# Other orders of TensorE, VectorE and ScalarE in the token stage and beside the first attention image

## The chip, the cores and the metric

The kernel runs on all 8 cores of one Trainium2 chip. Each core works on 8 of the 64 images and no core waits for another. The metric is the device time of the slowest core, in microseconds, as the median of several runs; one further execution of the same program was taken by the hardware profiler.

## The reference

A small vision tower on 64 images of 224 x 224 pixels: 196 tokens per image, 192 numbers per token, 12 heads of 16. Cut to what matters here, with n an image:

```python
h = patches @ tok_W.T                            # token embedding
h = h + ttt_attention(layernorm(h))              # one inner gradient step per head
#   z = k @ W1 + b1; g = gradient of a layer norm of z against (v - k), times a learned rate
#   W1n = W1 - k.T @ g;  out = proj(q + layernorm(q @ W1n + b1n))
h = h + moe(layernorm(h))                        # 4 experts, the best one per token
#   chosen = one_hot(argmax(x @ router)); y = gelu(x @ w1[e]) @ w2[e] + b2[e], kept where chosen
h = h + causal_attention(layernorm(h))           # rotary positions, a sink column in the softmax
h = h + soft_moe(layernorm(h))                   # 64 experts of 16 slots
#   phi_n = phi * rsqrt(sum(phi ** 2 over experts) + 1e-6)
#   logits = x @ phi_n; softmax over tokens fills the slots, softmax over slots mixes them back
```

## The kernel before, in words

Everything is float32 but for one mask. A core treats its 8 images one after the other; the 196 tokens of an image are two tiles (t = 0, 1) of 98 rows. Each engine has its own program, an order written out by hand; engines wait for one another on semaphores that count up, and within an engine the order of the program is the order of execution. A wait in one engine's program therefore holds up all that is queued behind it there.

The token stage (`token_stages`) is a pipeline over images. In step s the engines work on three of them: f = s (embedding, layer norm, the projections to z, k and rate), m = s - 1 (gradient, new weights W1n, zbar, its layer norm, the output) and n = s - 2 (the choice of an expert and the experts). `body(f, m, n)` of each engine lists one step, so step 0 has only f, step 1 has f and m, and steps 2 to 7 all three.

The parts of TensorE's step, in order before: project_q (L480), embed (L440), m_turn_x (L531 to L533), hidden (L545 for the pairs of half rows, K=64; L551 for the blocks, K=128), router (L566, L569), gradient (L490), skip_out (L513, L514), zbar (L500), turn_x (the transposes of L91), last_hidden (pair 2 by L545, blocks 4 and 5 by L551), turn_chosen (L586), project_z (L456), bias (L594), outputs(n, 0) (whole blocks L608, K=128; shared ones L613, K=64), turn_zb (L91), project_out (L522), outputs(n, 1), project_kl (L456).

A second chain runs beside it. After the gradient VectorE makes w_1n (L918 to L925), TensorE makes zbar from it (into the bank GB), ScalarE squares it (L752), VectorE makes the variance (L858, L860), POOL takes the root of 24 numbers per row (L348, `zbar_root`), VectorE multiplies (normalise_zbar, L936, gives zb), TensorE turns zb, ScalarE copies zbT (L757), and project_out needs that copy. VectorE also reads the router's logits (L965), chooses an expert per token (L971 to L981, nine small operations that depend on one another), and adds bias and experts (L988, L998). add_bias and the four add_expert each raise `y_used`, `Y_USES` = 5 per image; hidden(n) and outputs(n, 1) wait for it, as they write the banks that these read.

In steps 1 to 4 VectorE has an extra piece each, `attention.prepare` (the table `PIECES`): piece 0 (L1371 to L1379) prepares weights of the attention, piece 1 (L1384, L1387) sums the squares of phi and adds epsilon, pieces 2 and 3 (L1392) scale the two halves of phi by the roots that POOL made in between.

Behind the last step the engines work through a joint, also written out by hand, in which the token stage's last two images (`before` = 6 and `last` = 7) interleave with the attention's image 0 (`att`): fold_shift, turn_x (L91), project_v and project_qk (L1501), rotate_terms (L1914, L1916) and rotate_sums (L1926), turn_qk and turn_last_qk (L1526), copies of qkT by ScalarE (L1778) and VectorE (L1951, L1958), four groups of scores (L1558, mask L1562), peaks (L1934, L1937), exponentials (L1791), turn_scores (L1571), copies of weightsT by ScalarE (L1800) and VectorE (L1945, weightsT_last), values (L1588, L1589). scores(0, g) waits for both copies of group g - 1. ScalarE alternates there between the exponentials of the attention and the gelus of the experts, which need different tables. For the last image out_bank is GB, not KL. After turn_x(2) the joint ends and the attention's own loop, `att.body(m)` for m = 1 to 7, begins.

## Time and profile before

| what | value |
|---|---|
| three runs | 767.18, 770.45, 766.79 us, median 767.18 |
| the profiled execution | 771.66 us, of which 769.4 us are the span of core 7, the slowest |
| spans of cores 0 to 7 | 763.5, 757.0, 757.4, 751.4, 763.2, 758.0, 764.0, 769.4 us |
| mean granted clock of TensorE, core 7 | 0.925 |
| busy on core 7, share of the span | TensorE matmul 90%, weight load 77%, VectorE 60%, ScalarE 41%, POOL 23% |
| the chain that ended last, by engine | TensorE 72%, VectorE 14%, DMA 5%, ScalarE 4% |

In rows of the profile PE is TensorE's matmul, PEld its weight load, DVE VectorE, ACT ScalarE, POOL GpSimd, and L456 is line 456 of the kernel. A row of the timeline merges neighbouring instructions of one form (x8: eight of them; a float32 matmul counts as several); the bracket at its end is the engine's idle time just before and what ended it. The granted clock is 1.00 at 2.4 GHz and 0.50 at 1.2 GHz, and a value between is a mean over a stretch. All rows are of core 7 where no other is named.

### The profile page before, as it was taken

The page shows a single profiled execution, that of the slowest core. Times are in us where ns is not written, and L with a number is a line of the kernel's source. Part 1 is how long each engine was busy: PE and PEld are TensorE (multiplying, and loading weights), DVE is VectorE, ACT ScalarE, POOL GpSimd, SP SyncE. Part 2 cuts the span into 40 slices and gives each one's busy share as a digit, 9 for nine tenths or more (in the row PEclk, how much of TensorE's full clock was granted, in tenths as well). Part 3 has the DMA queues.
Part 4 walks back from the last instruction along what each step waited for, and adds up shares of the span by engine and source line. Part 5 has one row for each costly group of instructions (what it writes and reads, how often), then busy time and mean ns, then how long its engine had stood idle before and what let it go on. Part 6 is the DMA issues. An engine that isn't in the chain of part 4 may idle for free.

```text
span 769.4 us, 13605 instructions; the slowest of 8 cores (751.4 to 769.4 us)
## 1 busy us (share of the span) xinstructions
PE 695.7 (90%) x5160; PEld 589.5 (77%) x5160; DVE 457.9 (60%) x1419; ACT 314.8 (41%) x878; POOL 174.0 (23%) x174
## 2 busy tenths in 40 slices
PE   4687999999997889999999999988879989999995
PEld 3456677877776657788887787776769989999995
DVE  4347367776685254788888889768543323333326
ACT  1114143343432423656667675665433332232311
POOL 2352545555522000011111111111100111011112
PEclk9858599999998576999999999999869999999999
DMA  9100000000000046001101010110675999999522
GB/s 226 40 1 12 0 12 12 12 1 1 1 1 1 0 117 202 1 3 42 42 2 42 2 43 2 42 42 1 175 196 152 262 279 319 290 294 302 115 62 63
DMA packets 44888, 65.59 MB, mean 85 GB/s; under 512 B 2640, under 2 KB 35190, under 8 KB 44503
## 3 DMA queue, kind: packets, MB, share of 16 engines
q1 hardware_dynamic: 35240, 58.28, 26.4%
q10 hardware_dynamic: 9584, 6.45, 4.2%
q8 instruction: 41, 0.67, 0.4%
q14 instruction: 23, 0.19, 0.1%
HBM read 50.93 MB, written 7.50 MB: 76 GB/s over the span
## 4 chain that ended last, share of the span: by engine, by line
PE 72%; DVE 14%; DMA 5%; ACT 4%; issue 2%; POOL 2%; SPq 0%; POOLq 0%; ACTq 0%; DVEq 0%
PE psum L2370 7%; PE psum L2379 6%; PE psum L456 5%; PE psum L2339 5%; PE psum L1645 5%; PE psum L1501 4%; PE psum L1691 4%; DMA expw_x<-slots 3%; PE psum L608 3%; PE psum L2345 3%; PE psum L1571 3%; PE psum L551 2%; PE psum L1558 2%; PE psum L522 2%; ACT ad_weights L1791 2%
## 5 line engine op out<-in xcount | busy, mean ns | idle before, releaser
L2448 ACT ACTIVATE exp_hid<-psum,expw_vectors 128x128 f32<-128x128 f32 x192 | 51.7, 401 | 110.7 <-PE psum L2345 110.6
L1791 ACT ACTIVATE ad_weights<-psum,ad_npk 98x98 f32<-98x98 f32 x192 | 56.4, 399 | 33.3 <-DVE ad_npk L1937 33.2
L1447 POOL TENSOR_TENSOR ad_s_rstd<-ad_s_veps,ad_mhalf 128x2 f32<-128x2 f32 x32 | 22.6, 706 | 177.5 <-DVE ad_s_veps L2031 177.5
L2303 POOL TENSOR_TENSOR exp_y_tile<-exp_y_tile,exp_b 128x768 f32<-128x768 f32 x14 | 23.2, 1677 | 156.2 <-DMA exp_y_tile<-exp_y 156.2
L2488 DVE COPY exp_y<-psum 128x384 f32<-128x384 f32 x32 | 17.9, 558 | 60.6 <-PE psum L2370 60.6
L1645 PE MATMUL psum<-ad_d_xnT,ad_phi 96*128 96x196 f32 x256 | 51.0, 345 | 0.6 <-ACT ad_d_xnT L1818 0.6
L1691 PE MATMUL psum<-ad_d_xn,ad_d_weights 98*128 98x193 f32 x256 | 49.9, 338 | 1.6 <-ACT ad_slot_in L1838 1.6
L456 PE MATMUL psum<-tm_w_in,tm_xnT 96*98 96x384 f32 (+3 forms) x128 | 44.7, 504 | 3.3 <-DVEq L1067 2.1
L348 POOL TENSOR_TENSOR tm_zrstd<-tm_zvar,tm_mhalf 98x24 f32<-98x24 f32 x8 | 34.7, 4343 | 54.0 <-DVE tm_zvar L860 54.0
L2379 PE MATMUL psum<-exp_y_tile,mix_weights 128*98 128x193 f32 x256 | 46.3, 330 | 0.7 <-DVE exp_acc L2505 0.7
L1691 PEld LDWEIGHTS psum<-ad_d_xn,ad_d_weights 98*128 98x128 f32 x256 | 42.5, 193 | 5.7 <-issue 4.4
L2370 PE MATMUL psum<-expw_w,exp_hid 128*128 128x192 f32 x264 | 46.1, 328 | 0.0
L1645 PEld LDWEIGHTS psum<-ad_d_xnT,ad_phi 96*128 96x128 f32 x256 | 43.2, 196 | 2.1 <-ACT ad_d_xnT L1818 0.8
L2370 PEld LDWEIGHTS psum<-expw_w,exp_hid 128*128 128x128 f32 x264 | 43.2, 190 | 0.5
L2379 PEld LDWEIGHTS psum<-exp_y_tile,mix_weights 128*98 128x98 f32 x256 | 41.0, 165 | 2.3 <-issue 1.0
L1934 DVE TENSOR_REDUCE ad_peak<-psum 98x9 f32<-98x882 f32 x32 | 34.4, 1074 | 10.4 <-PE psum L1562 10.4
L1501 PE MATMUL psum<-ad_w_in,ad_xnT 96*98 96x192 f32 (+3 forms) x128 | 39.4, 447 | 0.0
L1571 PE MATMUL psum<-ident,ad_weights 98*98 98x98 f32 x288 | 36.3, 265 | 2.5 <-ACT ad_weights L1791 0.9
L456 PEld LDWEIGHTS psum<-tm_w_in,tm_xnT 96*98 96x98 f32 (+1 forms) x128 | 24.1, 199 | 18.7 <-issue 13.5
L348 POOL TENSOR_TENSOR tm_grstd<-tm_gvar,tm_mhalf 98x24 f32<-98x24 f32 x8 | 33.3, 4160 | 20.9 <-DVE tm_gvar L860 20.9
L1838 ACT ACTIVATE ad_slot_in<-psum,ad_s_shift,ad_s_rstd 128x192 f32<-128x192 f32 x64 | 29.9, 529 | 19.8 <-POOL ad_s_shift L1461 19.8
L2339 PE MATMUL psum<-exp_xT_a,expw_w 128*128 128x128 f32 x288 | 36.2, 285 | 0.7 <-ACT exp_hid L2448 0.7
(261 smaller groups left out, 1544.5 us busy)
## 6 DMA issues: line engine op xcount, KB each, us to landing
expw_w<-in_soft_w SPq DMA_DIRECT2D x23, 1152.0 KB, 15.4
exp_w<-in_soft_w SPq DMA_DIRECT2D x9, 1152.0 KB, 14.1
expw_x<-slots SPq DMA_DIRECT2D x16, 384.0 KB, 13.5
exp_y_tile<-exp_y ACTq DMA_DIRECT2D x64, 96.0 KB, 8.0
slots<-ad_slot_in SPq DMA_DIRECT2D x7, 768.0 KB, 3.3
tm_xp<-in_patches SPq DMA_DIRECT2D x8, 196.0 KB, 2.6
tm_moe<-in_moe SPq DMA_DIRECT2D x1, 1259.0 KB, 12.3
out<-exp_acc SPq DMA_DIRECT2D x8, 147.0 KB
```

Of the source, the lines that this page charges most:

```text
L348: nc.gpsimd.tensor_tensor(out[:], x[:], mhalf[:, 0:x.shape[1]], ALU.pow).then_inc(done, 1)
L456: mm = nc.tensor.matmul(o, xnT[f.b][0:K, c, t * TP:(t + 1) * TP], w_in[0:K, c, lo:hi], start=c == 0, stop=c == 1)
L1501: mm = nc.tensor.matmul(o, xnT[0:K, c, t * TP:(t + 1) * TP], w_in[0:K, c, lo:hi], start=c == 0, stop=c == 1)
L1571: mm = nc.tensor.transpose(ps[0:TP, j, columns], weights[:, j, columns], ident[0:TP, 0:TP])
L1645: mm = nc.tensor.matmul(ps[0:128, cols_bank(n, q), s * TOKENS:(s + 1) * TOKENS], phi[:, c, (2 * q + s) * 128:(2 * q + s + 1) * 128], d_xnT ...
L1691: mm = nc.tensor.matmul(ps[0:128, sums_bank(n, q), s * (D + 1):(s + 1) * (D + 1)], d_weights[q % 2][:, t, s * 128:(s + 1) * 128], d_xn[n % ...
L1791: ins = nc.scalar.activation(weights[:, j, columns], ps[0:TP, j, columns], ACT.Exp, bias=npk[:, h, t:t + 1])
L1934: nc.vector.tensor_reduce(peak[:, group, 2:2 + CAUSAL // TP], ps[0:TP, 0:GH, 0:CAUSAL].rearrange("p h (b k) -> p h b k", k=TP), AX_X, ALU. ...
L2339: nc.tensor.matmul(out_at(m, e), w_1[k % W1_BUFS][:, e, m * 128:(m + 1) * 128], xT_a[k % 2][:, e], start=m == 0, stop=False, skip_group_ch ...
L2370: mm = nc.tensor.matmul(ps[0:ROWS, bank, parity * D:(parity + 1) * D], hid[k % 2][:, m, e], w_2[k % W2_BUFS][:, e, m], start=m == 0, stop= ...
L2379: mm = nc.tensor.matmul(ps[0:TP, bank, t * (D + 1):(t + 1) * (D + 1)], mix_weights[:, n, tile, tokens], y_tile[tile % Y_BUFS][:, n], start ...
L2448: ins = nc.scalar.activation(hid[k % 2][:, m, e], ps[0:128, HIDS[e], m * ROWS:(m + 1) * ROWS], ACT.Gelu, bias=b_1[:, k * GE + e, m:m + 1])
```

## The change

All edits are of order and of waits; no arithmetic operation is added or dropped.

- TensorE, token step: the pair of last_hidden goes ahead of zbar, its blocks stay behind turn_x; project_z is split by tile, tile 0 ahead of turn_chosen, tile 1 behind it, each with a signal of its own, and ScalarE squares each tile behind its own signal; outputs(n, 0) is split, turn_zb going between its whole and its shared blocks. m_turn_x gets one more wait, on `y_used`.
- VectorE, token step: `prepare` moves from ahead of read_logits to behind z_variance, ahead of normalise_zbar, in steps 1 to 4.
- The joint, TensorE: turn_qk(0) ahead of turn_zb, turn_last_qk ahead of outputs(before, 1) with its separate wait dropped, turn_x(1) ahead of router(last).
- The joint, ScalarE: weights_exp(0, 1) ahead of v_out(1).
- The joint, VectorE: rotate_sums(0) ahead of normalise_zbar; qkT_last and m_normalise ahead of add_expert 2 and 3 of image 6; normalise(1) ahead of read_logits; weightsT_last(0, 2) ahead of layernorm(2).

```diff
--- before.py
+++ after.py
@@ -456,12 +456,11 @@
                 mm = nc.tensor.matmul(o, xnT[f.b][0:K, c, t * TP:(t + 1) * TP], w_in[0:K, c, lo:hi], start=c == 0, stop=c == 1)
             return mm
 
-        def project_z(f):
-
-            pe.wait_ge(xnT_done, f.n + 1)
-            for t in range(TT):
-                mm = project(f, Z[t][0:TP, 0:2 * D], 0, 2 * D, t)
-            mm.then_inc(z_psum, 1)
+        def project_z(f, t):
+
+            if t == 0:
+                pe.wait_ge(xnT_done, f.n + 1)
+            project(f, Z[t][0:TP, 0:2 * D], 0, 2 * D, t).then_inc(z_psum, 1)
 
         def project_kl(f):
 
@@ -526,6 +525,8 @@
         def m_turn_x(n):
 
             pe.wait_ge(m_xn_done, n.n + 1)
+            if n.n is not FIRST:
+                pe.wait_ge(y_used, n.n * Y_USES - 1)
             for t in range(TT):
                 a_at, b_at = (slice(c * TOKENS + t * TP, c * TOKENS + (t + 1) * TP) for c in range(2))
                 nc.tensor.transpose(YB[:, a_at], m_xn[:, t, 0:KA], ident[0:TP, 0:TP])
@@ -571,12 +572,20 @@
             mm.then_inc(logits_psum, 1)
 
 
-        def last_hidden(n):
+        def last_hidden_pair(n):
 
             pe.wait_ge(gelu_done, n.n * BLOCKS + 4)
             hidden_pairs((2,))
+
+        def last_hidden_blocks(n):
+
             hidden_blocks((4,))
             hidden_blocks((5,))
+
+        def last_hidden(n):
+
+            last_hidden_pair(n)
+            last_hidden_blocks(n)
 
         def turn_chosen(n):
 
@@ -595,24 +604,35 @@
                                       start=t == 0, stop=True, skip_group_check=True)
             mm.then_inc(y_psum, 1)
 
-        def outputs(n, pair):
+        def output_places(pair):
+
+            return (YB, WHOLE[2 * pair]), (HB[1 - pair], WHOLE[2 * pair + 1])
+
+        def whole_outputs(n, pair):
 
             if pair == 0:
                 pe.wait_ge(gelu_done, n.n * BLOCKS + 6)
             else:
                 pe.wait_ge(y_used, n.n * Y_USES + 2)
-            shared = (1, 4)[pair]
-            places = ((YB, WHOLE[2 * pair]), (HB[1 - pair], WHOLE[2 * pair + 1]))
-            for out, b in places:
+            for out, b in output_places(pair):
                 for t in range(TT):
                     nc.tensor.matmul(out[0:TP, t * D:(t + 1) * D], hidT[:, b, t * TP:(t + 1) * TP], w_2[:, b],
                                      start=t == 0, stop=False, skip_group_check=True)
+
+        def shared_outputs(pair):
+
+            shared = (1, 4)[pair]
             for t in range(TT):
-                for half, (out, b) in enumerate(places):
+                for half, (out, b) in enumerate(output_places(pair)):
                     rows = slice(half * KB, (half + 1) * KB)
                     mm = nc.tensor.matmul(out[0:TP, t * D:(t + 1) * D], hidT[rows, shared, t * TP:(t + 1) * TP], w_2[rows, shared],
                                           start=False, stop=True, skip_group_check=True)
             mm.then_inc(y_psum, 1)
+
+        def outputs(n, pair):
+
+            whole_outputs(n, pair)
+            shared_outputs(pair)
 
         def body(f, m, n):
 
@@ -625,14 +645,17 @@
             if n is not None: router(n)
             if m is not None: gradient(m)
             if m is not None: skip_out(m)
+            if n is not None: last_hidden_pair(n)
             if m is not None: zbar(m)
             if f is not None and f.n is not FIRST: turn_x(f)
-            if n is not None: last_hidden(n)
+            if n is not None: last_hidden_blocks(n)
+            if f is not None: project_z(f, 0)
             if n is not None: turn_chosen(n)
-            if f is not None: project_z(f)
+            if f is not None: project_z(f, 1)
             if n is not None: bias(n)
-            if n is not None: outputs(n, 0)
+            if n is not None: whole_outputs(n, 0)
             if m is not None: turn_zb(m)
+            if n is not None: shared_outputs(0)
             if m is not None: project_out(m)
             if n is not None: outputs(n, 1)
             if f is not None: project_kl(f)
@@ -665,19 +688,18 @@
         att.project_qk(0, 0)
         bias(before)
         outputs(before, 0)
+        att.turn_qk(0)
         turn_zb(last)
-        att.turn_qk(0)
         skip_out(last)
         project_out(last)
+        att.turn_last_qk()
         outputs(before, 1)
-        pe.wait_ge(zbT_done, IMAGES)
-        att.turn_last_qk()
         att.scores(0, 0)
 
         m_turn_x(last)
         hidden(last)
+        att.turn_x(1)
         router(last)
-        att.turn_x(1)
         att.turn_scores(0, 0)
         last_hidden(last)
         att.scores(0, 1)
@@ -722,8 +744,8 @@
 
         def z_squares(f):
 
-            act.wait_ge(z_psum, f.n + 1)
             for t in range(TT):
+                act.wait_ge(z_psum, f.n * TT + t + 1)
                 nc.scalar.activation(sq[:, t], Z[t][0:TP, 0:D], ACT.Square).then_inc(sq_done, 1)
 
         def z_out(f):
@@ -827,8 +849,8 @@
         gelu(last, 3, (4,))
         gelu(last, 4, (5,))
         chosenT_out(last)
+        att.weights_exp(0, 1)
         att.v_out(1)
-        att.weights_exp(0, 1)
         att.weightsT_out(0, 1)
         att.weights_exp(0, 2)
         att.weightsT_out(0, 2)
@@ -1013,13 +1035,13 @@
             if f is not None and f.n is not FIRST: layernorm(f, early)
             if m is not None: new_w1(m, late)
             if f is not None and f.n is not FIRST: normalise(f)
-            for piece in PIECES.get(step, ()):
-                attention.prepare(dve, piece)
             if n is not None: read_logits(n)
             if n is not None: choose(n, moe)
             if m is not None: zbar_variance(m, late)
             if n is not None: residuals(n, moe)
             if f is not None: z_variance(f, early)
+            for piece in PIECES.get(step, ()):
+                attention.prepare(dve, piece)
             if m is not None: normalise_zbar(m)
             if n is not None: add_bias(n, moe)
             if n is not None: add_expert(n, 0)
@@ -1088,25 +1110,25 @@
         zbar_variance(last, late)
         att.rotate_terms(0, 0)
         add_bias(before, moe)
+        att.rotate_sums(0)
         normalise_zbar(last)
-        att.rotate_sums(0)
         add_expert(before, 0)
         add_expert(before, 1)
         att.qkT_half(0)
         add_residual(last)
         m_layernorm(last, moe_own[last.n])
+        att.qkT_last()
+        m_normalise(last)
         add_expert(before, 2)
         add_expert(before, 3)
-        att.qkT_last()
 
         moe = moe_own[last.n]
-        m_normalise(last)
         att.peaks(0, 0)
         att.layernorm(1)
+        att.normalise(1)
         read_logits(last)
         choose(last, moe)
         residuals(last, moe)
-        att.normalise(1)
         att.weightsT_last(0, 0)
         att.peaks(0, 1)
         add_bias(last, moe)
@@ -1117,8 +1139,8 @@
         att.rotate_terms(1, 0)
         add_expert(last, 2)
         add_expert(last, 3)
+        att.weightsT_last(0, 2)
         att.layernorm(2)
-        att.weightsT_last(0, 2)
         att.peaks(0, 3)
         att.sink_shift(0)
         att.rotate_terms(1, 1)
```

## Rows read from the trace of the kernel before

**Rows 1.** The page's clock line: TensorE's granted clock in tenths, 40 slices.

```profile
PEclk9858599999998576999999999999869999999999
```

**Rows 2.** Stretches, core 7: length, PE, PEld, DVE, ACT, POOL busy, PEclk, DMA, GB/s.

```profile
57.96:95.22 37.26, 32.64 (x150) 24.07 (x148) 20.63 (x61) 11.62 (x26) 15.18 (x9) 0.70 0.02 6
119.61:144.01 24.40, 22.81 (x150) 18.14 (x149) 18.28 (x59) 9.54 (x22) 13.66 (x10) 1.00 0.03 9
144.01:167.53 23.52, 22.64 (x150) 18.24 (x148) 16.51 (x58) 9.42 (x22) 12.07 (x8) 1.00 0.03 10
243.20:289.16 45.96, 39.36 (x253) 28.21 (x253) 19.00 (x58) 18.61 (x49) 1.39 (x2) 0.66 0.19 53
292.45:328.31 35.86, 34.93 (x285) 27.87 (x284) 24.77 (x71) 18.22 (x55) 2.28 (x4) 0.87 0.23 76
328.31:362.16 33.85, 33.11 (x305) 27.51 (x303) 28.97 (x93) 22.07 (x62) 4.95 (x10) 1.00 0.06 25
```

**Rows 3.** The same view of core 4, its step 2.

```profile
56.75:87.86 31.11, 26.49 (x150) 20.32 (x148) 20.53 (x61) 11.58 (x26) 14.06 (x8) 0.88 0.02 7
```

**Rows 4.** Timeline of step 2: start, length, engine, line, tiles, wait before.

```profile
68.12 3.04 DVE L1384 TENSOR_REDUCE ad_phi_sum<-ad_slot_in 96x8 f32<-96x512 f32 x3
...
74.06 0.48 PE L586 MATMUL psum<-ident,tm_chosen 98*4 98x98 f32 x2 [3.71 <-DVE tm_chosen L978]
```

**Rows 5.** Timeline of an undisturbed step of the token stage.

```profile
152.88 0.93 PE L500 MATMUL psum<-tm_w_1n,tm_qT 97*98 97x96 f32 x8 [0.31 <-DVE tm_w_1n L925]
...
155.82 4.40 POOL L348 TENSOR_TENSOR tm_zrstd<-tm_zvar,tm_mhalf 98x24 f32<-98x24 f32 x1 [5.34 <-DVE tm_zvar L860]
...
158.23 0.89 PE L594 MATMUL psum<-tm_moe,tm_chosenT 4*98 4x192 f32 x4
...
158.92 0.55 DVE L858 TENSOR_REDUCE tm_gvar<-tm_sq 98x24 f32<-98x384 f32 x1 [2.72 <-ACT tm_sq L727]
...
160.26 0.56 DVE L936 TENSOR_TENSOR tm_zb<-psum,tm_zrstd 98x384 f32<-98x384 f32 x1 [0.57 <-POOL tm_zrstd L348]
...
160.52 0.90 PE L613 MATMUL psum<-tm_moe,tm_hidT 64*98 64x192 f32 x8
...
161.35 0.54 PE L91 MATMUL psum<-ident,tm_zb 98*96 98x98 f32 x4
...
162.46 1.54 PE L522 MATMUL psum<-tm_w_pg,tm_zbT 96*98 96x192 f32 x8 [0.57 <-ACT tm_zbT L757]
```

**Rows 6.** Timeline of step 3, VectorE's piece of phi.

```profile
104.54 1.21 DVE L1392 TENSOR_TENSOR ad_phi<-ad_phi,ad_phi_sum 96x1024 f32<-96x1024 f32 x1
```

**Rows 7.** Timeline of step 1, first and last operation of piece 0.

```profile
39.75 0.16 DVE L1371 COPY ad_shift_w<-ad_att_weights 96x2 f32<-96x2 f32 x1
...
41.38 0.31 DVE L1379 TENSOR_SCALAR ad_att_weights<-ad_att_weights 96x192 f32<-96x192 f32 x1
```

**Rows 8.** Timeline of the joint, from zb to the first scores.

```profile
234.23 0.54 PE L91 MATMUL psum<-ident,tm_zb 98*96 98x98 f32 x4 [1.64 <-DVE tm_zb L936]
...
236.21 0.49 PE L513 MATMUL psum<-tm_w_qp,tm_xnT 97*98 97x192 f32 x2
...
243.20 0.78 PE L1558 MATMUL psum<-ad_qkT 32*98 32x98 f32 x12 [1.62 <-DVE ad_qkT L1958]
```

**Rows 9.** Timeline of the joint, ScalarE's tables and TensorE until the second scores.

```profile
247.49 1.76 ACT L1791 ACTIVATE ad_weights<-psum,ad_npk 98x98 f32<-98x98 f32 x6
...
249.27 1.28 ACT L768 ACT_TABLE_LOAD   x1
...
250.56 1.37 ACT L768 ACTIVATE tm_hidT<-psum,tm_moe 128x196 f32<-128x196 f32 x4
...
254.39 0.89 PE L91 MATMUL psum<-ident,ad_xn 98*96 98x98 f32 x4 [2.89 <-DVE ad_xn L82]
...
259.24 1.31 PE L1558 MATMUL psum<-ad_qkT 32*98 32x98 f32 x12
```

**Rows 10.** Timeline of the joint, the last scores of image 0.

```profile
280.38 0.76 PE L1558 MATMUL psum<-ad_qkT 32*98 32x98 f32 x12 [2.21 <-DVE ad_weightsT L1945]
```

## The prediction

> **What bounds the kernel now.** TensorE is busy 90% of the span of the slowest core (core 7), so I read first not who is busiest but where TensorE waits and at which of its two levels it runs. The page's clock line [rows 1] (40 slices of 19.2 us) is under full clock in four places: slices 1 and 2 and again slice 4, in the early token stage; in slices 12 to 15, where the last token images meet the first attention image; and in slices 28 and 29, behind the last attention image, which the change doesn't touch. Cut at the start of project_q (L480), the windows give the price [rows 2]: an undisturbed step of the token stage takes 23.52 us at clock 1.00, a step with a third or fourth piece of phi on VectorE 24.40, step 2 takes 37.26 at 0.70, and the joint from the first scores to turn_x(2) 45.96 at 0.66. A mean of 0.70 over 37.26 us is (1 - 0.70) x 37.26 / 0.5 = 22.4 us at 1.2 GHz instead of 2.4. Core 4 does the same step in 31.11 us at 0.88 [rows 3], 7.5 us at the low level. Both lengths add up: 23.5 + 3.7 (a wait) + half of the low time is 31.0 for core 4 and 38.4 for core 7 (some of its low time passed in waits). So a wait costs itself and then half of what TensorE does until its clock is back, and that second part differs from core to core.
>
> The wait in step 2 [rows 4]: TensorE sits 3.71 us before turn_chosen, as VectorE sums phi (three reductions 3.04 us, the four about 4.1) ahead of read_logits and choose. In an undisturbed step [rows 5] TensorE has only two waits, 0.31 for w_1n and 0.57 for the copy of zbT.
>
> **The change, part by part.** All of it on core 7, against its own execution (span 769.4, time 771.66); the median of the three runs shown, 767.18, is 0.9942 of that, and the forecast is scaled by it.
>
> Token step. The last pair of hidden (K=64) moves into the wait for w_1n. Its four matmuls fill the 0.31, but zbar can't start sooner, as it still needs w_1n; worth 0.31 at most and 0 at least on that chain, and I take 0. Project_z in two halves lets half the squares start early; the variance that follows only feeds x_hat of the next step, so nothing. What counts is the chain zbar, squares, variance, root, zb: the root on POOL takes 4.40 us and zb is ready at 160.26 + 0.56 = 160.82 [rows 5], and no edit moves that. TensorE now turns zb behind whole_outputs. It would get there at about 160.0 (160.52 less the half microsecond that the pair left behind), so it waits some 0.9 us, turns at 160.87 instead of 161.35, then does shared_outputs (160.52 to 161.35, 0.83) where it sat 0.57 for zbT, and project_out starts at about 162.05 instead of 162.46 [rows 5]. **Gain 0.4 a step**; the new wait of 0.9 is smaller than those that were followed by a low clock. What is queued behind it is shared_outputs, and so add_expert 0 and 1 (some 0.6 later); outputs(1) waits for add_expert 0, which is still done before project_out ends. The added wait of m_turn_x on y_used costs nothing in the steps: VectorE makes m_xn behind those adds anyway.
>
> Steps 3 and 4. A piece of phi (1.2 us [rows 6]) leaves the path to choose, where it cost 24.40 - 23.52 = 0.88, and stands behind z_variance. There the variance, which began at 158.92, begins at about 158.2 (the pair's half microsecond and one square sooner) and takes 0.75, so the piece ends at about 160.2, and the root at 155.82 + 4.40 = 160.22 [rows 5]: it hides wholly, and without that cover it would cost up to 1.2. **Gain 0.88 + 0.4 in each, 2.5 together**; steps 5 to 7 give **1.2**.
>
> Step 2. The sums of phi stand beside a root too, but they are longer than the cover. From the end of project_z TensorE has bias and whole_outputs, 158.23 to 160.52, 2.3 us. VectorE waits 0.5 for the second square and has the variance (0.75), the sums (4.2) and zb (0.56): 6.0 us [rows 4, 5]. So the wait of 3.7 doesn't go; **it moves** behind whole_outputs, in front of turn_zb, at some 3.7 us (2.8 more than the 0.9 there now). The clock will fall again, since it fell behind a wait of this size on both cores shown [rows 2, 3]. What differs is what follows: shared_outputs covers the copy of zbT, and from there to the next project_q I find no wait, while half of project_z and the bias are already done at full clock. I take 6 us at the low level, near core 4's 7.5 [rows 3], with core 7's 22.4 as the other end and none as the first. Step 2 is then 23.1 + 2.8 + 3 = 29: **gain 8** (core 4: 2), between 0 and 11.
>
> Step 1. Piece 0 ran from 39.75 to 41.69 [rows 7] while VectorE had nothing due. Behind z_variance it delays zb by its 1.94, less 0.2 that half the squares save. TensorE has nothing else there: **loss 1.8**.
>
> The joint. Before, zb is ready at 234.2 and TensorE sat 1.64 for it; then it turned qk, and from 236.21 (skip_out) to 241.58 it worked through skip_out, project_out, outputs(before, 1) and the last turn, and sat 1.62 before the scores at 243.20 [rows 8]. Now qk is turned inside the first wait. From 234.23 there follow turn_zb (0.35) and the same 5.4 us: scores at 239.9, if VectorE's copy qkT_last, which no longer stands behind add_expert 2 and 3, is done (out_psum about 237.4, residual 0.6, statistics 1.1, copy 0.6: 239.6). **Gain 3.3.** The new wait of m_turn_x stands here: it needs add_expert 2, which VectorE finishes near 241.3, TensorE arriving at 241; behind it hidden(last) waits for add_expert 3, near 242. I price both at 0.5 (0 to 1.5), inside the count that follows.
>
> Then turn_x(1). Before, TensorE sat 2.89 until 254.39 [rows 9], because normalise(1) stood behind read_logits and choose, and these behind router. Now VectorE normalises as soon as the peaks are out, turn_x(1) comes at about 246 behind hidden, with a wait of some 1.0, and the router is behind it. After that ScalarE sets the pace: table, exponentials 1.76, table 1.28, four gelus 1.37 [rows 9], 5.7 us from about 243.4, so last_hidden at 249.1 and the next scores at about 250.4 instead of 259.24: **5.5 more**. The Trainium skill (ScalarE: Activation LUTs, What ACT_TABLE_LOAD costs) puts a switch of table at about 2.66 us, of which half is a drain; by that this chain would be 2.8 longer and the gain 2.7. The trace disagrees: the load of 249.27 takes 1.28 and the gelus start at 250.56, 0.01 behind it.
>
> Up to the last scores: the wait of 2.21 at 280.38 [rows 10] loses layernorm(2) (1.1) out of its way: **0.9**. The swap of v_out(1) and the exponentials brings these forward by one copy, 0.5, inside a stretch that the table load bounds: 0 to 0.5, taken as 0. The rest of this stretch is the clock. 45.96 us at 0.66 are 31 us low; were it all at full clock, some 7 more would go. But three waits of 1.0 to 1.4 remain by my reckoning (for normalise(1), for the gelus, for weightsT_last(0, 2)), and the old joint shows a fall after one of 1.62. I take it that the slowest core falls in one of them and gets nothing of the 7. Joint: 3.3 + 5.5 + 0.9, rounded to **10**, from 4 to 17. Image 1 (35.86 at 0.87 against 33.85 for image 2 [rows 2]) I leave as it is; 2 us could go.
>
> **Sum**: +1.8 - 8 - 2.5 - 1.2 - 10 = -20, so 771.66 becomes 751.7, and scaled 747. A core like 4 gains 14 from 763.2 and ends at the same 749 of span, so the slowest changes little by who it is.
>
> **The rivals.**
> A, the clock holds in the joint (waits of 1.0 to 1.4 don't pull it down) and step 2 recovers at once: joint 17, step 2 9.5, image 1 1: 29 in all, 738. For it: 1.64 at 234.23 was followed by no low clock on core 7 [rows 8].
> B, the joint swings low: the many short waits keep TensorE at 1.2 GHz from about 245 to image 1, the ScalarE chain no longer hides its work, and of the joint 5 is left, of step 2 5: 12 in all, 755. For it: the joint was at 0.66 already [rows 2]. The Trainium skill (TensorE: Matmul & The Clock Gate, A second HAM failure mode: psum-queue depth-cycling) tells of a kernel whose short idles between groups of matmuls make the clock swing. Against it: the undisturbed steps, with their two short waits each, stay at 1.00.
> C, the change doesn't do what it says: the moved sums keep core 7's 22.4 low us in step 2 and the joint is bound by VectorE's adds as before: +1.8 - 2.5 - 1.2, 765.
> D, slower, one mechanism: TensorE, fallen in the waits before turn_x(2), stays low through image 1. TensorE is busy 33.1 of 33.85 us of an image at full clock [rows 2], so a whole image at 1.2 GHz adds up to 30: 777. It decides against me once the added low time passes 40 us, half of which eats the 20. Against: image 1 now has (1 - 0.87) x 35.86 / 0.5 = 9 us low.
>
> **How the numbers follow.** Forecast 747 with 0.5, A 0.2, B 0.2, C 0.05, D 0.05. The range 735 to 760 holds the forecast, A and B with their own spread. About 0.5% (4 us) is what a measurement of this kernel can tell from no change: faster 0.9 (forecast, A, B), same 0.05 (C), slower 0.05 (D).
>
> **What would show it.** Right: no wait before turn_chosen in step 2, one of 3 to 4 us before turn_zb; steps 3 to 7 all near 23.1; step 1 longer by 2; scores(0, 0) 3 us sooner after zb; turn_x(1) ahead of the router with a wait near 1. Wrong: a step 2 over 33, steps over 23.5 (then zb was not the limit), or a joint over 40 us from scores to turn_x(2), or a clock under 0.9 in image 1 on most cores.

## The result, and the profile after

The changed kernel takes 746.38 us (median of 4 runs, 744.23 to 750.97) against 768.82 us for the kernel before in the same session (766.79 to 771.67): a ratio of 0.971, 95% interval 0.966 to 0.977. Forecast were 747 us, 735 to 760. Its profiled execution took 744.23 us; the slowest core is now core 0 with a span of 742.0. Some executions of any of these kernels are slower on one die, with a lower clock there, and are left out of the ratios; of the run with the joint alone, below, only two of four remain, 751.89 and 753.07 us, and its median is not used.

Below, low time is time in which TensorE ran at 1.2 GHz, an undisturbed step is one of steps 5 to 7, in which VectorE has no piece, and the joint's length is that from its first scores to turn_x(2).

The page's clock line, core 0, 40 slices of 18.6 us:

```profile
PEclk9858799999999979999999999998889999999998
```

Against [rows 1] the slices 12 to 15 are at 0.9 but for one 0.7 (counted from 0, number 14, where image 1 begins); before they were at 0.8, 0.5, 0.7 and 0.6. The first slices, in steps 1 and 2, are little better.

Stretches of core 0 (length, busy times of PE, PEld, DVE, ACT, POOL, clock): step 2, a step with a piece of phi, an undisturbed step, last project_q to first scores, scores to turn_x(2), image 1:

```profile
59.60:91.36 31.76, 28.25 (x150) 22.22 (x149) 20.59 (x61) 11.46 (x26) 15.14 (x9) 0.79 0.03 7
114.57:137.81 23.24, 22.57 (x150) 18.07 (x149) 18.22 (x59) 9.39 (x22) 13.71 (x10) 1.00 0.03 9
137.81:161.03 23.22, 22.56 (x150) 18.15 (x149) 16.43 (x58) 9.39 (x22) 12.07 (x8) 1.00 0.04 10
207.47:232.66 25.19, 24.37 (x165) 19.51 (x164) 19.39 (x62) 7.92 (x19) 6.71 (x5) 1.00 0.00 1
232.66:264.40 31.74, 26.64 (x255) 19.12 (x253) 20.33 (x62) 18.05 (x49) 1.51 (x3) 0.99 0.14 40
267.69:302.02 34.33, 33.43 (x285) 26.71 (x284) 24.75 (x71) 18.12 (x55) 2.28 (x4) 0.91 0.36 116
```

The same view of core 4, scores to turn_x(2):

```profile
224.32:262.13 37.81, 33.26 (x255) 23.61 (x253) 20.34 (x62) 18.02 (x49) 1.51 (x3) 0.80 0.16 40
```

The joint has two lengths now: 31.74 us on cores 0 to 3 and 7, and 37.8 on cores 4 to 6, where the clock falls 9 us behind the first scores and stays low for 13.7. On cores 2 and 3 the clock holds throughout; on the other six it falls in the last 1.5 us before turn_x(2), and image 1 then begins low. Before, the joint took 42 to 46 on the eight cores (core 7: [rows 2]). Step 2 takes 28.5 to 31.8 (before 31.1 to 37.3), the steps behind it 23.2 on every core.

TensorE and VectorE in step 2, core 0:

```profile
76.04 3.02 DVE L1406 TENSOR_REDUCE ad_phi_sum<-ad_slot_in 96x8 f32<-96x512 f32 x3
78.98 1.05 DVE L1406 TENSOR_REDUCE ad_phi_sum<-ad_d_weights 96x8 f32<-96x512 f32 x1
80.16 0.55 DVE L958 TENSOR_TENSOR tm_zb<-psum,tm_zrstd 98x384 f32<-98x384 f32 x1
...
80.76 0.89 PE L91 MATMUL psum<-ident,tm_zb 98*96 98x98 f32 x4 [3.50 <-DVE tm_zb L958]
```

The wait before turn_chosen [rows 4] is gone, and 3.50 us stand in front of turn_zb: it has moved, as forecast.

TensorE's waits in the joint, core 0, with the first scores between the first two:

```profile
227.11 0.54 PE L91 MATMUL psum<-ident,tm_zb 98*96 98x98 f32 x4 [0.49 <-DVE tm_zb L958]
232.66 0.76 PE L1580 MATMUL psum<-ad_qkT 32*98 32x98 f32 x12
234.28 0.28 PE L532 MATMUL psum<-ident,tm_m_xn 98*128 98x98 f32 x1 [0.46 <-DVE tm_acc L1020]
235.55 0.94 PE L546 MATMUL psum<-tm_m_xnT,tm_moe 64*128 64x196 f32 x8 [0.57 <-ACT tm_m_xnT L784]
238.65 0.54 PE L91 MATMUL psum<-ident,ad_xn 98*96 98x98 f32 x4 [0.64 <-DVE ad_xn L82]
241.29 0.60 PE L546 MATMUL psum<-tm_m_xnT,tm_moe 64*128 64x196 f32 x4 [0.50 <-ACT tm_hidT L790]
242.69 0.76 PE L1580 MATMUL psum<-ad_qkT 32*98 32x98 f32 x12
257.48 0.76 PE L1580 MATMUL psum<-ad_qkT 32*98 32x98 f32 x12 [1.19 <-DVE ad_weightsT L1967]
```

The 1.64, 1.62 and 2.89 us of [rows 8, 9] have become five waits of about half a microsecond (that of m_turn_x, priced at 0.5, is 0.46), and the 2.21 of [rows 10] is 1.19. The second scores come 10.0 us behind the first, before 16.0 [rows 8, 9].

ScalarE between these two scores, core 0:

```profile
235.52 1.28 ACT L1813 ACT_TABLE_LOAD   x1
236.81 1.75 ACT L1813 ACTIVATE ad_weights<-psum,ad_npk 98x98 f32<-98x98 f32 x6
238.58 1.28 ACT L790 ACT_TABLE_LOAD   x1
239.87 1.37 ACT L790 ACTIVATE tm_hidT<-psum,tm_moe 128x196 f32<-128x196 f32 x4
```

### The profile page after: what moved, and what is told of

Read it like the earlier page. It is cut to its first block, busy times and chain, and to the rows that moved or that the text cites. A ratio compares the mean times of both kernels' runs of the same rounds, so it can differ in the third digit from the quotient of the medians.

```text
span 742.0 us, 13612 instructions; the slowest of 8 cores (731.1 to 742.0 us)
## 1 busy us (share of the span) xinstructions
PE 675.3 (91%) x5160; PEld 576.9 (78%) x5160; DVE 457.0 (62%) x1419; ACT 312.3 (42%) x878; POOL 174.2 (23%) x174
## 4 chain that ended last, share of the span: by engine, by line
PE 66%; DVE 16%; ACT 5%; DMA 5%; POOL 5%; issue 2%; ACTq 0%; POOLq 0%; DVEq 0%; SPq 0%
PE psum L2392 7%; PE psum L2401 6%; PE psum L2361 5%; PE psum L1667 5%; PE psum L1713 4%; PE psum L1523 4%; POOL tm_zrstd L348 4%; DMA expw_x<-slots 3%; PE psum L456 3%; PE psum L2367 3%; ACT ad_weights L1813 3%; PE psum L1580 2%; PE psum L1593 2%; PE psum L91 2%; PE psum L552 2%
## 5 line engine op out<-in xcount | busy, mean ns | idle before, releaser
L2325 POOL TENSOR_TENSOR exp_y_tile<-exp_y_tile,exp_b 128x768 f32<-128x768 f32 x14 | 23.2, 1677 | 153.8 <-DMA exp_y_tile<-exp_y 153.8
L1667 PE MATMUL psum<-ad_d_xnT,ad_phi 96*128 96x196 f32 x256 | 52.6, 353 | 0.6 <-ACT ad_d_xnT L1840 0.6
L1667 PEld LDWEIGHTS psum<-ad_d_xnT,ad_phi 96*128 96x128 f32 x256 | 44.8, 202 | 2.1 <-ACT ad_d_xnT L1840 0.8
L456 PE MATMUL psum<-tm_w_in,tm_xnT 96*98 96x384 f32 (+3 forms) x128 | 43.2, 481 | 3.3 <-DVEq L1089 2.1
L1593 PE MATMUL psum<-ident,ad_weights 98*98 98x98 f32 x288 | 34.4, 253 | 2.6 <-ACT ad_weights L1813 0.9
L1523 PE MATMUL psum<-ad_w_in,ad_xnT 96*98 96x192 f32 (+3 forms) x128 | 36.7, 422 | 0.0
L2361 PEld LDWEIGHTS psum<-exp_xT_a,expw_w 128*128 128x128 f32 x288 | 34.8, 199 | 1.1 <-issue 1.0
```

The source lines that it names most:

```text
L456: mm = nc.tensor.matmul(o, xnT[f.b][0:K, c, t * TP:(t + 1) * TP], w_in[0:K, c, lo:hi], start=c == 0, stop=c == 1)
L1523: mm = nc.tensor.matmul(o, xnT[0:K, c, t * TP:(t + 1) * TP], w_in[0:K, c, lo:hi], start=c == 0, stop=c == 1)
L1593: mm = nc.tensor.transpose(ps[0:TP, j, columns], weights[:, j, columns], ident[0:TP, 0:TP])
L1667: mm = nc.tensor.matmul(ps[0:128, cols_bank(n, q), s * TOKENS:(s + 1) * TOKENS], phi[:, c, (2 * q + s) * 128:(2 * q + s + 1) * 128], d_xnT ...
L2361: nc.tensor.matmul(out_at(m, e), w_1[k % W1_BUFS][:, e, m * 128:(m + 1) * 128], xT_a[k % 2][:, e], start=m == 0, stop=False, skip_group_ch ...
```

## The experiments

**The three parts, each alone on the kernel before.** First the pieces of phi on VectorE:

```diff
-            for piece in PIECES.get(step, ()):
-                attention.prepare(dve, piece)
             if n is not None: read_logits(n)
...
             if f is not None: z_variance(f, early)
+            for piece in PIECES.get(step, ()):
+                attention.prepare(dve, piece)
```

> The kernel before with one edit alone: VectorE's pieces of phi behind z_variance. Theory (the wait of step 2 moves from turn_chosen to turn_zb, and pieces 2 and 3 hide beside the root): step 1 on an undisturbed core 1.8 us longer, no wait before turn_chosen in step 2 and one of 2.5 to 3.5 before turn_zb, steps 3 and 4 at 23.5 instead of 24.4, steps 5 to 7 and the joint as before. Rival (the low clock of step 2 came from what stood ahead of it, not from the wait): step 2 stays at 31 to 37 us with its clock of 0.70 to 0.88, although the wait has moved. Time by the theory about 5 to 8 us below the kernel before, by the rival none.

The time is 0.990 of before (0.985 to 0.994), or 8 us less. Step 1 takes 33.4 to 34.2 on seven cores (31.8 to 32.3 before), step 2 takes 29.5 to 30.8 on all eight, steps 3 and 4 take 23.52 and 23.72. Core 7, step 2 and the wait in it:

```profile
59.91:89.96 30.05, 26.25 (x150) 20.96 (x148) 20.61 (x61) 11.47 (x26) 15.14 (x9) 0.88 0.03 7
...
82.10 0.54 PE L91 MATMUL psum<-ident,tm_zb 98*96 98x98 f32 x4 [2.90 <-DVE tm_zb L936]
```

The theory stands: the wait has moved. Behind it TensorE ran low for 3.4 to 6.8 us, where core 7 ran low for 20 before. The piece of step 4 sticks out of its cover by 0.2.

Then the token step's orders on TensorE and ScalarE (the hunks of project_z, last_hidden, outputs, turn_zb, z_squares and m_turn_x's wait):

> The kernel before with the token step's edits on TensorE and ScalarE alone (the pair ahead of zbar, project_z in halves, turn_zb between whole and shared outputs, the added wait of m_turn_x). Theory (the chain of zbar to zb sets the step, and turning zb sooner hides the copy of zbT): steps 5 to 7 at 23.2 instead of 23.5, steps 3 and 4 at 24.1, step 2 with its wait before turn_chosen and as long as before. Rival (the wait of m_turn_x or the later adds take it back): steps 5 to 7 at 23.5 or over. Time by the theory 1.5 to 3 us below the kernel before, by the rival no change.

The time is 0.993 of before (0.988 to 0.997). Steps 5 to 7 take 23.2, as expected, but steps 3 and 4 do not take 24.1: they take 26.0 to 27.6 and 24.35 to 26.0. Core 0, steps 3 and 4, and the wait in step 3:

```profile
89.20:116.83 27.63, 25.83 (x150) 20.42 (x149) 17.74 (x59) 9.40 (x22) 15.04 (x9) 0.88 0.03 8
116.83:142.82 25.99, 24.19 (x149) 19.27 (x148) 17.62 (x59) 9.40 (x22) 11.93 (x7) 0.93 0.03 8
...
107.20 0.54 PE L91 MATMUL psum<-ident,tm_zb 98*96 98x98 f32 x4 [1.80 <-DVE tm_zb L959]
```

With a piece of phi still ahead of choose, zb is late by that piece, and turn_zb, now in front of shared_outputs, waits 1.80. After this wait the clock fell on all eight cores in step 3 and on five in step 4 (cores 1, 2 and 4 had the same wait in step 4 and kept their clock: 24.35). This is the cost of turning zb sooner where its cover is missing, and neither theory had it. Step 2 was shorter than before, too: its wait before turn_chosen is 2.82 instead of 3.71, and it takes 30.2 to 31.1.

Last the joint's orders (all hunks behind the token steps, and m_turn_x's wait, which they need):

> The kernel before with the joint's edits alone. Theory (the joint's gain stands by itself): from the last project_q to the first scores 25.2 us instead of 28.6 to 31.8, from there to turn_x(2) 31.7 us on the cores that keep their clock and 38 on those that don't, token steps as before; time 11 to 17 us below the kernel before. Rival (the joint keeps its clock only because the token stage before it has no step with a long wait): first to last length of the joint 36 to 40 us on most cores, time 6 to 9 us below.

The two times, 751.89 and 753.07 us, are 17 us below the 769.8 of the kernel before in that session. Core 3 and core 4, scores to turn_x(2):

```profile
235.45:267.21 31.76, 26.66 (x255) 19.12 (x253) 20.33 (x62) 18.09 (x49) 1.51 (x3) 0.99 0.17 39
```

```profile
232.31:270.15 37.84, 33.27 (x254) 23.72 (x253) 20.35 (x62) 18.06 (x49) 1.52 (x3) 0.80 0.14 39
```

The joint's gain stands by itself, with the same two lengths as in the whole change (three cores at 37.8, five at 31.7 to 33.3), although step 2 of the token stage still has its wait of 3.7. By the times, the parts add up to more than the whole: 1.0%, 0.7% and 2.3% by themselves, 2.9% together, the first two uncertain by about half a percent each and the third taken from two runs. By the mean span of the eight cores in one profile each, the parts give 5.9, 2.9 and 16.6 us, 25.4 in all, and the whole change 23.4 (21.8 in a second profile, below). Step 2 doesn't add, as each of the first two parts brings it to some 30 us and together they bring it to 28.5 to 31.8; steps 3 and 4 do better together (2.3 us gained) than the parts by themselves (1.5 gained and 3.0 lost). The joint's edits but for turn_x(1), next, were not run one by one; what each gives is read from the trace of the whole.

**Inside the joint: turn_x(1) put back** in the changed kernel.

```diff
-        att.turn_x(1)
         router(last)
+        att.turn_x(1)
...
-        att.normalise(1)
         read_logits(last)
         choose(last, moe)
         residuals(last, moe)
+        att.normalise(1)
```

> The changed kernel with one pair of edits undone: turn_x(1) again behind the router on TensorE, normalise(1) again behind choose and residuals on VectorE. Theory (this pair gives the most of the joint, 5.5 us at full clock by the prediction, and the wait it leaves pulls the clock down): a wait of 2 to 3 us before turn_x(1), from the first scores to turn_x(2) 37 us or more on every core where the changed kernel has 31.7, time 5 to 9 us above the changed kernel. Rival (ScalarE's tables set the pace anyway): last_hidden of the last image starts no later than 1 us after where it does in the changed kernel, and the time is within 2 us of it.

The time is 0.978 of before (0.974 to 0.982), 754.04 us, about 7 us above the changed kernel. Core 0, scores to turn_x(2), and the wait:

```profile
228.76:269.74 40.98, 34.18 (x255) 24.57 (x253) 20.34 (x62) 18.64 (x49) 1.52 (x3) 0.78 0.15 50
...
237.70 0.54 PE L91 MATMUL psum<-ident,ad_xn 98*96 98x98 f32 x4 [2.89 <-DVE ad_xn L82]
```

The wait of [rows 9] is back to the hundredth, the clock falls on every core, and the stretch takes 39.3 to 41.0 instead of 31.7. So this one pair of edits gives 7.6 to 9.2 where the clock then holds, and 1.5 to 3.2 where it doesn't; the rival falls.

**Inside the step: which edit gives the 0.3 us.** One kernel has turn_zb back behind shared_outputs; another has the pair back beside its blocks. Each was run once, for its trace:

```diff
             if n is not None: whole_outputs(n, 0)
-            if m is not None: turn_zb(m)
             if n is not None: shared_outputs(0)
+            if m is not None: turn_zb(m)
```

> The changed kernel with turn_zb again behind the shared blocks of outputs(n, 0). Theory (the 0.3 us of a step come from turning zb sooner): project_out waits 0.57 for the copy of zbT again and steps 3 to 7 are at 23.5. Rival (they come from the pair of hidden in the wait for w_1n, or from the earlier squares): steps 3 to 7 stay at 23.2 to 23.3.

```diff
-            if n is not None: last_hidden_pair(n)
             if m is not None: zbar(m)
             if f is not None and f.n is not FIRST: turn_x(f)
-            if n is not None: last_hidden_blocks(n)
+            if n is not None: last_hidden(n)
```

> The changed kernel with the pair of last_hidden again behind zbar, next to its blocks. Theory now (two limits lie within 0.1 us of each other: TensorE's own work, which the pair shortens by filling the wait for w_1n, and the chain to zb; turning zb sooner hides the copy of zbT whether or not the pair moved): TensorE waits 0.3 for w_1n again and about 0.3 instead of 0.66 for zb, and steps 3 to 7 stay at 23.2 to 23.3. Rival (only the pair brings anything): steps 3 to 7 at 23.5 to 23.6.

With turn_zb back, an undisturbed step takes 23.13, 0.1 less than with it in front; core 0:

```profile
173.92 0.90 PE L628 MATMUL psum<-tm_moe,tm_hidT 64*98 64x192 f32 x8
174.75 0.54 PE L91 MATMUL psum<-ident,tm_zb 98*96 98x98 f32 x4
175.86 1.54 PE L521 MATMUL psum<-tm_w_pg,tm_zbT 96*98 96x192 f32 x8 [0.57 <-ACT tm_zbT L778]
```

With the pair back, it takes 23.23 with waits of 0.32 and 0.27 (steps 3 and 4, 23.5); core 4:

```profile
144.48 0.93 PE L499 MATMUL psum<-tm_w_1n,tm_qT 97*98 97x96 f32 x8 [0.32 <-DVE tm_w_1n L946]
152.47 0.54 PE L91 MATMUL psum<-ident,tm_zb 98*96 98x98 f32 x4 [0.27 <-DVE tm_zb L957]
```

Either edit alone gives 0.3 to 0.4 and both together 0.3. The first theory (only the earlier turn) falls, and so does the rival of the second (only the pair). Both kernels still have project_z in halves, which was not run alone; TensorE's waits leave it nothing. They were 0.31 and 0.57 before [rows 5], 0.88 in all; without the earlier turn only the 0.57 is left; without the pair it is 0.32 and 0.27, which is 0.29 less in all, and the step is 0.29 shorter. In the kernel before, zb lay ready half a microsecond before TensorE came to turn it, so what shortens TensorE's own work counts; with both edits TensorE comes first and waits 0.67 for zb.

**Taking the waits away.** The pieces one place earlier, in VectorE's wait for the second square:

```diff
+            for piece in PIECES.get(step, ()):
+                attention.prepare(dve, piece)
             if f is not None: z_variance(f, early)
-            for piece in PIECES.get(step, ()):
-                attention.prepare(dve, piece)
```

> The changed kernel with the pieces of phi one place earlier, between residuals and z_variance, where VectorE sat 2.1 us for the second square. Theory (the wait sets the low clock, and its length decides): step 1 is 1.8 us shorter (32 on most cores), the wait before turn_zb in step 2 falls from 3.5 to about 1.7, step 2 is 24 to 28 us instead of 28.5 to 31.8, steps 3 to 7 stay at 23.2; time 3 to 6 us below the changed kernel. Rival (step 2 is low because step 1 left TensorE low): step 2 stays above 28.

The time is 0.966 of before (0.961 to 0.970), 742.73 us. Step 1 takes 31.1 to 31.9 on seven cores, and step 2 takes 24.4 to 26.0; step 3 takes 23.48, 0.25 more than in the changed kernel. TensorE's wait in step 2, core 0:

```profile
76.42 0.54 PE L91 MATMUL psum<-ident,tm_zb 98*96 98x98 f32 x4 [1.33 <-DVE tm_zb L958]
```

No core fell after it, although step 1 again left TensorE low for the first 0.8 to 4.1 us of step 2. So what step 2 lost in the changed kernel came with the wait of 3.5, but for those first microseconds.

Then the sums of phi in halves, the second in step 3, the scaling in steps 4 and 5:

```diff
-PIECES = {1: (0,), 2: (1,), 3: (2,), 4: (3,)}
+PIECES = {1: (0,), 2: (1,), 3: (4,), 4: (2,), 5: (3,)}
...
-        if piece == 1:
-            for part in range(2 * DC):
+        if piece in (1, 4):
+            half = piece // 4
+            for part in (2 * half, 2 * half + 1):
```

> As the kernel before it in this list, and the sums of phi split over steps 2 and 3 (two reductions, 2.0 us, and an epsilon each; the scaling pieces follow in steps 4 and 5). Theory: both halves fit into VectorE's wait, no wait over 0.9 before turn_zb anywhere, step 2 at 23.2 to 24 on every core, time 6 to 9 us below the changed kernel. Rival (step 2 is low because step 1 left TensorE low, or the fill of the pipeline pulls it down): step 2 stays at 26 or more.

The time is 0.955 of before (0.950 to 0.961), 735.36 us, 11 us below the changed kernel where 6 to 9 were expected; in its profile no core has a joint over 32.6. Step 2 takes 23.7 to 24.3 on seven cores and 25.3 on one, all of what is over 23.2 being low time carried in from step 1; VectorE, core 0:

```profile
69.28 2.04 DVE L1407 TENSOR_REDUCE ad_phi_sum<-ad_slot_in 96x8 f32<-96x512 f32 x2
...
73.42 0.56 DVE L958 TENSOR_TENSOR tm_zb<-psum,tm_zrstd 98x384 f32<-98x384 f32 x1 [1.19 <-POOL tm_zrstd L348]
```

VectorE waits for the root again, as in an undisturbed step, so the half is hidden.

zbar_variance in the middle of choose, on the changed kernel:

```diff
             for e in range(1, EXPERTS):
+                if e == 2 and between is not None:
+                    between()
...
-            if n is not None: choose(n, moe)
-            if m is not None: zbar_variance(m, late)
+            if n is not None: choose(n, moe, lambda: zbar_variance(m, late))
+            elif m is not None: zbar_variance(m, late)
```

> The changed kernel with zbar_variance in the middle of choose, six small operations in, as ScalarE's squares of zbar were done 0.5 us before VectorE came to them. Theory (the chain from zbar to zb still sets the step): the wait of 0.66 before turn_zb falls to about 0.2 and steps 3 to 7 to 22.75, some 3 us in all. Rival (TensorE's own work now sets the step, or the later choice delays turn_chosen): steps 3 to 7 stay within 0.1 of 23.23.

The time is 0.964 of before (0.959 to 0.969). An undisturbed step falls by more than expected, to 22.54 for 22.75; on core 0 it has no wait of TensorE left,

```profile
159.61:182.15 22.54, 22.54 (x149) 18.15 (x148) 16.52 (x58) 9.40 (x22) 11.84 (x8) 1.00 0.00 1
```

and the steps with a piece take 23.1, as the piece, still behind z_variance, no longer fits beside the earlier root.

Not all of it is the earlier start. VectorE's residual addition (L981) began just before POOL's root in the changed kernel and begins behind it here; first the changed kernel, then this one, core 0:

```profile
149.44 0.55 DVE L981 TENSOR_TENSOR tm_acc<-h,tm_m_xn 98x384 f32<-98x384 f32 x1
149.61 4.40 POOL L348 TENSOR_TENSOR tm_zrstd<-tm_zvar,tm_mhalf 98x24 f32<-98x24 f32 x1 [5.34 <-DVE tm_zvar L882]
```

```profile
170.98 4.17 POOL L348 TENSOR_TENSOR tm_zrstd<-tm_zvar,tm_mhalf 98x24 f32<-98x24 f32 x1 [4.89 <-DVE tm_zvar L882]
171.34 0.55 DVE L981 TENSOR_TENSOR tm_acc<-h,tm_m_xn 98x384 f32<-98x384 f32 x1
```

Counted from w_1n, zb comes 0.69 us sooner: 0.45 because the root starts sooner, and the rest because it takes 4.17 instead of 4.40. That the addition's place makes it shorter fits both traces, but no run moved the addition alone.

**Together, beside the changed kernel on the same chip.** The changed kernel was run again, then with the sums in halves and the earlier zbar_variance:

> The changed kernel itself, unedited, on the same chip as the next two, so that they can be compared with it directly: 0.966 to 0.977 of the kernel before, steps 3 to 7 at 23.23, joint 31.7 or 37.8 by core.

> The changed kernel with the sums of phi in halves ahead of z_variance and zbar_variance in the middle of choose. Theory (the two gains add, as one removes a wait of steps 1 and 2 and the other shortens the chain to zb in every step): steps 3 to 7 all at 22.5, step 2 at 23 to 24.5, time 3 to 6 us below that with the sums in halves alone, so about 0.948 of the kernel before. Rival (with zb sooner the halves no longer fit beside the root): steps 2 to 5 at 23 or over, time as with the sums in halves alone, 0.955.

The last adds this to the joint:

```diff
         att.project_v(0)
-        att.project_qk(0, 1)
         zbar(last)
+        att.project_qk(0, 1)
...
-        att.turn_qk(0)
         turn_zb(last)
+        att.turn_qk(0)
...
-        att.rotate_terms(0, 1)
         zbar_variance(last, late)
+        att.rotate_terms(0, 1)
```

> As the one before it in this list, and in the joint zbar(last) ahead of project_qk(0, 1), its variance ahead of the rotation, and zb turned ahead of qk. Theory (the wait of 0.49 for zb goes and project_out, the residual and m_xn come about 1 us sooner): first scores 24.7 us or less behind the last project_q instead of 25.2, no wait over 0.3 before m_turn_x, 1 us less than without it. Rival (VectorE's rotation, which now starts behind zbar_variance, takes it back): first scores at 25.2 or later and the time the same.

| kernel | median, us | ratio to before (95%) |
|---|---|---|
| the changed kernel | 746.69 | 0.972 (0.969 to 0.975) |
| both edits | 732.02 | 0.953 (0.950 to 0.955) |
| and zbar in the joint | 731.34 | 0.953 (0.950 to 0.956) |

In the steps the two edits add up: steps 3 to 7 of core 0 take 22.53 to 22.55 and step 2 takes 23.33. In time both edits beat the earlier zbar_variance alone (0.964), but 0.953 is not the 0.948 expected and can't be told from the 0.955 of the sums in halves alone. The edit in the joint moved the first scores from 25.19 to 24.91 behind the last project_q; 24.7 or less was expected. The wait of 0.49 for zb went down to 0.34, that of 0.46 before m_turn_x stayed, and the time can't be told from that without the edit, as the rival had it.

The changed kernel's second profile shows the other case of the joint on its slowest core, core 0 with 744.5 us. Its step 2 and its joint:

```profile
58.03:88.80 30.77, 27.25 (x146) 21.53 (x145) 20.47 (x59) 11.48 (x26) 15.42 (x10) 0.81 0.03 7
231.18:269.00 37.82, 33.25 (x255) 23.63 (x253) 20.34 (x62) 18.05 (x49) 1.51 (x3) 0.80 0.14 39
```

## Why the prediction was right, and where it was not

The time was right, and so was most of the mechanism: where the waits go and what the orders give. What missed is the low clock, in step 2, in the joint and behind it, and with it three terms of the sum. Measured is core 7 before against the slowest core after, core 0, in the two profiled executions:

| term | forecast, us | core 0 | core 0, second profile |
|---|---|---|---|
| step 1 | +1.8 | +1.7 | +1.3 |
| step 2 | -8 | -5.5 | -6.5 |
| steps 3 and 4 | -2.5 | -2.3 | -2.3 |
| steps 5 to 7 | -1.2 | -0.9 | -0.9 |
| joint, to the first scores | -3.3 | -3.4 | -3.4 |
| joint, to turn_x(2) | -6.4 | -14.2 | -8.1 |
| image 1 | 0 | -1.5 | -0.3 |
| all the rest of the span | 0 | -1.3 | -4.8 |
| whole span | -20 | -27.4 | -25.0 |

- **Step 1, steps 3 and 4**: as reckoned. Both pieces of phi hide in the changed kernel (23.21 and 23.24).
- **Step 2**: the wait moved and is 3.50 for the 3.7 forecast. What was mis-sized is the low time: I took 6 us behind the wait, and core 0 had 10.2 there and 2.8 more at the step's start, carried in from step 1. On cores 2 to 6 the step takes 28.5 to 28.9, near the 29 of the forecast, with 3.4 low behind the wait. The 6 was set by core 4's 7.5 [rows 3], of which 3.9 had been carried in from step 1 as well.
- **The undisturbed step**: 23.22 for 23.1. The new wait is 0.67 (0.9 forecast); turn_zb and shared_outputs then take 1.30 up to project_out where I counted 1.18. "What counts is the chain zbar, squares, variance, root, zb" was too narrow: before the change TensorE's own work was just as long, so the pair, which I priced at nothing, is worth as much by itself as the earlier turn.
- **"no edit moves that"**, said of the chain to zb, holds for this change, but the last three of choose's eight small operations stood in it: with zbar_variance ahead of them, 0.7 us a step go.
- **The joint up to the first scores and up to the second**: 3.4 for 3.3, and then 6.0 for 5.5 on core 0. Table, exponentials, table and gelus of ScalarE stand back to back there, as in [rows 9]: each load takes 1.28 and what follows starts 0.01 behind it. The Trainium skill (ScalarE: Activation LUTs, What ACT_TABLE_LOAD costs) states about 2.66 us for every switch, about 1.28 of them the load and the rest a drain; the trace agrees with the load and shows no drain. The 3.3 is core 7's, whose clock held there before; on cores 1 to 5, where it fell, 5.1 to 6.6 went.
- **The clock in the joint** is the term that failed: "the slowest core falls in one of them and gets nothing of the 7". The three waits reckoned at 1.0 to 1.4 were 0.64, 0.50 and 1.19. Core 0 held its clock until 0.6 us before turn_x(2) and had 14.2 for 6.4. This is rival A's half of the matter; its other half, a step 2 that recovers at once, didn't come. In the second profile the slowest core fell, and got 8.1. So both cases occur in one and the same program, with the same waits of 0.46 to 0.64, and the forecast took the worse of them. Rival B's swing is what three cores of eight show in the first profile, but at a price of 6.1 us (37.8 less 31.7); rival B had only 5 of the joint's gain left, and these cores have 8.1 behind the first scores alone. The Trainium skill (TensorE: Matmul & The Clock Gate, A second HAM failure mode: psum-queue depth-cycling) tells of a kernel whose short idles between groups of matmuls make the clock swing; those three cores agree with it, and the token steps, which wait 0.67 each and stay at 1.00, do not. Which core falls stays open. Nine of the profiles here have this joint, with the same waits up to where the clock first falls, and it takes 37.7 to 37.9 on none to five of the eight cores, 22 of 72 in all.
- **Rival D** has its fall, on six of eight cores, in the waits before turn_x(2), but not its price: the clock comes back after 10.2 to 13.7 us, and image 1 takes 32.0 to 35.7.
- **Rival A's support**, the 1.64 us at 234.23 that no low clock followed on core 7 [rows 8], was that core's: the same wait was followed by 3.4 to 6.8 us of low clock on cores 1 to 5.

That 747 met 746.38 so closely owes something to chance: the two profiled executions lie 27.4 us apart (771.66 and 744.23), their medians 22.4, as the profile of before was an execution near the upper end of its runs, and the sum, -20, was short by the joint's clock. In the second profile, where the sum fits the changed stretch (-20.2), another 4.8 us fell away in parts of the span that the change doesn't touch.

## What to carry to other kernels

An edit that moves a wait is worth what it saves of the low clock behind it; sum the work that is moved against the cover at its new place, and where it is longer, cut it into pieces that fit: here half of the sums in each of two steps removed the wait that the whole only moved. Where an order change makes an engine wait for a chain, look at what else stands ahead of the chain's links on their engines; zbar_variance three small operations sooner on VectorE was worth 0.7 us a step, three reorderings of TensorE 0.3. And try parts alone: the earlier turn of zb, which gave nothing in the whole change (23.22 with it, 23.13 without), came with up to 3.2 us a step (27.6 for 24.4) where a piece of phi still held zb up.

## What was not expected of the hardware

- A wait of 1.80 us before turn_zb was followed by a low clock on all cores in one step and on five of eight in the next, one of 1.64 (in the joint before) on five of eight, and one of 1.33 on none; the joint's series of waits of 0.46 to 0.64 was followed by a low clock on three cores of eight, though the program and its waits are the same on each.
- A table load of ScalarE didn't stand behind the wait of the activation that needs it. In the joint after, core 0, the load ran while VectorE's ad_npk, which the exponentials wait for, was not yet there:

```profile
244.38 1.28 ACT L1813 ACT_TABLE_LOAD   x1
245.68 1.75 ACT L1813 ACTIVATE ad_weights<-psum,ad_npk 98x98 f32<-98x98 f32 x6
...
244.99 0.17 DVE L1959 TENSOR_REDUCE ad_npk<-ad_peak 98x6 f32<-98x18 f32 x1
```

It began 0.6 us before ad_npk was made, so part of the load was hidden by that wait.
